# A fused Mamba and expert layer: the input norm of the next group moved from slots 13 and 14 to slots 3 to 5

**Profile.** One profiled execution on the slowest core, in us unless ns is written; L12 is line 12 of the kernel. 1 busy time (PEld: TensorE's weight loads), 2 busy tenths in 40 slices (PEclk: granted clock), 3 DMA queues, 4 the chain that ended last, 5 costly groups with the idle time before them and its releaser, 6 DMA issues.

```text
span 4945.0 us, 45551 instructions
## 1 busy us (share of the span) xinstructions
PE 4125.9 (83%) x13184; PEld 2397.2 (48%) x13184; DVE 4477.6 (91%) x5290; ACT 3561.6 (72%) x6434; POOL 3992.4 (81%) x2681
## 2 busy tenths in 40 slices
PE   3358888888888888888888888888888888888899
PEld 1125455455555455555455545455545545555555
DVE  4989999999999999999999999999999999999951
ACT  4667777777777777777787777788777777777653
POOL 3888888888888888888888888888888888888860
PEclk7669999999999999999999999999999999999999
DMA  4887778778778878778878778878777877777850
GB/s 137 177 170 166 161 170 176 167 165 170 162 166 176 173 161 173 165 163 172 175 162 173 164 160 174 175 167 171 163 162 170 178 168 166 165 161 164 174 111 9
DMA packets 262507, 801.34 MB, mean 162 GB/s; under 512 B 31264, under 2 KB 31536, under 8 KB 253552
## 3 DMA queue, kind: packets, MB, share of 16 engines
q0 software_dynamic: 156672, 604.05, 62.1%
q1 hardware_dynamic: 105584, 194.39, 13.4%
HBM read 176.52 MB, written 17.83 MB: 39 GB/s over the span
## 4 chain that ended last, share of the span: by engine, by line
DVE 26%; POOL 23%; issue 16%; ACT 12%; DMA 12%; PE 11%; SPq 0%; POOLq 0%; DVEq 0%; ACTq 0%
POOL hbuf L834 15%; DMA yacc<-hbuf 12%; DVE hbuf L712 11%; DVE dbu_ps L702 6%; DVE dtu L688 4%; PE f_ps L257 4%; ACT da L470 3%; POOL yacc L844 3%; PE r_ps L310 2%; PE r_ps L299 2%; DVE t_acc L670 2%; ACT dtu L590 2%; DVE dtu L751 2%; PE f_ps L291 1%; POOL o_n L867 1%
## 5 line engine op out<-in xcount | busy, mean ns | idle before, releaser
L834 POOL TENSOR_TENSOR hbuf<-hbuf,c_s 128x1024 f32<-128x1024 f32 x1024 | 2724.9, 2661 | 26.2 <-DVE hbuf L712 25.6
L712 DVE TENSOR_TENSOR_SCAN hbuf<-da,dbu_ps 128x512 f32<-128x512 f32 x2048 | 2377.6, 1201 | 181.8 <-DMA yacc<-hbuf 173.7
L470 ACT ACTIVATE da<-dt,vec 128x508 f32<-128x508 f32 x2048 | 1347.2, 708 | 22.2 <-DVE hbuf L712 21.3
L844 POOL DMA_DIRECT2D yacc<-hbuf x1024 | 907.0, 886 | 555.2 <-POOL hbuf L834 281.8
L257 PE MATMUL f_ps<-t_t,w_s 128*128 128x512 f32 x2048 | 1088.6, 667 | 297.3 <-DVE t_acc L670 273.4
L702 DVE TENSOR_TENSOR dbu_ps<-dtu,b_ps 128x512 f32<-128x512 f32 x2048 | 1315.6, 681 | 2.7 <-PE b_ps L252 0.7
L510 ACT ACTIVATE h<-f_ps,bn 128x512 f32<-128x512 f32 x1024 | 784.6, 769 | 678.5 <-PE f_ps L257 675.6
L291 PE MATMUL f_ps<-wo_s,h 128*128 128x256 f32 x4096 | 1041.8, 383 | 0.9 <-ACT h L510 0.9
L257 PE MATMUL f_ps<-h,w_s 128*128 128x512 f32 x2048 | 937.8, 595 | 27.9 <-DVE t_acc L670 27.1
L291 PEld LDWEIGHTS f_ps<-wo_s,h 128*128 128x128 f32 x4096 | 744.5, 192 | 195.8 <-issue 114.6
L257 PEld LDWEIGHTS f_ps<-t_t,w_s 128*128 128x128 f32 x2048 | 412.0, 208 | 809.4 <-issue 406.0
(11 more groups left out here) (87 smaller groups left out, 3390.3 us busy)
## 6 DMA issues: line engine op xcount, KB each, us to landing
yacc<-hbuf POOLq DMA_DIRECT2D x1024, 512.0 KB, 5.7
c_s<-c_hbm SPq DMA_DIRECT2D x512, 256.0 KB, 3.6
dt<-yacc POOLq DMA_DIRECT2D x32, 1024.0 KB, 10.0
dt<-zs POOLq DMA_DIRECT2D x32, 1024.0 KB, 10.1
x_in<-in_x SPq DMA_DIRECT2D x32, 512.0 KB, 6.0
t_acc<-in_x SPq DMA_DIRECT2D x32, 512.0 KB, 6.2
out_y<-t_acc SPq DMA_DIRECT2D x32, 512.0 KB, 5.8
w_s<-in_w SPq DMA_DIRECT2D x2, 2048.0 KB, 9.8
```

The costliest lines, as they stand in the source:

```text
L470: ins = act.activation(by_time(da[s % 2][:, d, :], 1), by_time(dt[par][:, d, :], 1), ACT.Exp, scale=a_neg[:, d, s:s + 1])
L712: dve.tensor_tensor_scan(hbuf[s % 2][:, c, :], da[s % 2][:, c, :], dbu_ps[:, c % 2, :], 0.0, ALU.mult, ALU.add).then_inc(scan_done, 1)
L834: pool.tensor_tensor(h, h, c, ALU.mult).then_inc(hp_done, 1)
L844: pool.dma_start(y, h, accum_op=ALU.add).then_inc(y_moved[half], 16)
```

**Timings so far.**

| what | value |
|---|---|
| time, median of 3 runs (lowest, highest) | 4946.81 us (4945.79, 4953.83) |
| profiled execution, its span | 4947.23 us, 4945.0 us |
| busy: VectorE (DVE), TensorE (PE), GpSimd (POOL), ScalarE (ACT) | 91%, 83%, 81%, 72% |
| granted clock of TensorE, mean | 0.94 |
| the chain that ended last | DVE 26%, POOL 23%, issue 16%, ACT 12%, DMA 12%, PE 11% |
| VectorE waits for moves of y, whole span | 173.7 us, 140 times |
| VectorE waits for the experts' third layer (PE L292) | 181.7 us, of which 142.3 after 4600 us and 39.1 from 400 to 4600 us |
| ScalarE in one body: sums and squares of x_in; the decay after them | 2106.31; 2110.26 |
| the load of x_in, from issue to landing | 6.0 us |

**Reference program.**

```python
# x = x + LN(mamba(LN_c(x)));  t = x as tokens;  t = t + experts(LN_t(t))
xz = xr @ W_in.T; xp, z = split(xz)                   # 256 -> 2 x 512
u = silu(causal_conv4(xp) + b_conv)
dt_raw, B, C = split(u @ W_xproj.T)                   # 16, 16, 16
dt = softplus(dt_raw @ W_dt.T + b_dt)
h = h * exp(dt * A) + dt * B * u;  y = (h * C).sum()  # over 128 steps of time, 16 states
y = (y + u * D_param) * silu(z) @ W_out.T             # then layer norm, gamma, beta, + x
w = softmax(mean_over_batch(LN_t(t)) @ Wr + br)       # 8 experts
y = sum_e w[e] * (relu(bn(relu(bn(x @ W1[e])) @ W2[e])) @ Wo[e] + bo[e])
```

**Patch.** The load of x_in for group k + 2 stands in slot 1 instead of slot 2. The statistics stand at the end of slot 3 of ScalarE instead of slot 13, and write to the other buffer of t_t, since the first is still read by the experts there. GpSimd's scale and bias stand in slot 4 instead of 14, ahead of the slot's product. The normalising stands in slot 5 instead of 14, behind the slot's first relu and ahead of the copy of the output projection.

```diff
@@ SyncE
-                    if s == 2 and project and not (isinstance(k, int) and k == NG - 2):
+                    if s == 1 and project and not (isinstance(k, int) and k == NG - 2):
                         sp.wait_ge(xt_ps, 2 * (k + 2))
                         sp.dma_start(tiled(x_in), x_rows(xv, k + 2)).then_inc(x_loaded, 16)
@@ ScalarE
                     expert_part(s, 0)
+                    if ahead and s == 5:
+                        normalise(LN_C, k + 2, x_in, x_in).then_inc(ln_out[LN_C], 1)
                     if mix and s == 5:
                         copy_out(0)
@@ ScalarE
-                    if ahead and s == 13:
+                    if ahead and s == 3:
                         act.wait_ge(x_loaded, 16 * (k + 3))
-                        statistics(LN_C, k + 2, x_in, t_t[par])
-                    if ahead and s == 14:
-                        normalise(LN_C, k + 2, x_in, x_in).then_inc(ln_out[LN_C], 1)
+                        statistics(LN_C, k + 2, x_in, t_t[1 - par])
@@ GpSimd
-                    if ahead and s == 14:
+                    if ahead and s == 4:
                         scale_and_bias(LN_C, k + 2)
```

**Estimate beforehand.** VectorE was taken to bound the kernel, idling about 7 us per group of some 150 us. 31 x 2.06 = 64 us, less 5 to 15 us given back, is about +52 us: 4999 us, range 4960 to 5017.

**After the run.** The edit hardly moved the run time (+0.45%).

| | before | after |
|---|---|---|
| time, median of 6 runs each (lowest, highest) | 4947.53 us (4944.10, 4953.83) | 4970.58 us (4962.85, 4974.40) |
| ratio, 95% interval | | 1.0045 (1.0034 to 1.0055) |
| profiled span | 4945.0 us | 4964.0 us |
| VectorE busy | 4477.6 us | 4427.0 us |
| TensorE's granted clock, mean | 0.94 | 0.946 |

The change makes the kernel 23 us slower, 0.45%. The forecast was 52 us slower.

The account below looks back on a forecast made before the run.

Parts of the forecast that it names:

- 2.06 us more of VectorE's wait in each body, 64 us: Normalising in slot 5 delays bc_row, so VectorE waits 2.06 us more there per group; 31 x 2.06 = 64 us.
- The forecast's other remark: GpSimd waits for ScalarE behind slot 5 too; its products and moves shift by 2 us, not absorbed by VectorE's later waits.
- What is taken away is hardly on the path: Slots 13 and 14: VectorE waits 1.43 us in slot 13 for a move of y; ScalarE idles behind the normalising anyway.
- 5 to 10 us of relief at VectorE's wait for the experts: VectorE's wait for the experts' third layer, about 39 us from 400 to 4600 us, shrinks by 5 to 10 us.
- took 12 us off its sum: Amount given back, subtracted from the 64 us; the prediction stated it as 5 to 15 us.
- this wait takes up the 2 us: Scale and bias in slot 4 delay GpSimd some 2 us, taken up by its wait for the output norm's squares in slot 6.
- The sums and squares land in idle time: About 4 us of ScalarE's sums and squares, moved to slot 3, fall in idle time of 3 to 5 us a slot.
- The load has time enough, it lands in 6 us: The load of x one slot earlier has time enough, since it lands in 6 us.

**Why the forecast had the direction right and the size wrong.**

**The main cause is the normalising of x in slot 5 of ScalarE.** The change costs 23 us. With the normalising alone put back to slot 14 and everything else of the change kept, the kernel took 4919.4 us, 25.7 us less than the kernel before timed beside it. So the place of the normalising is worth 49 us, and it turns a gain into a loss. It stands between a relu that has just waited for TensorE and the copy of the output projection, in a stretch of 15 us in which ScalarE has almost no idle time, so its 2.06 us delay all that follows.

**"2.06 us more of VectorE's wait in each body, 64 us": the delay came, in another place, and cost less.** The forecast put it at VectorE's wait for bc_row, ScalarE's copy of the projected rows in slot 6. That wait grew by only 0.33 us a body. The other 1.72 us came one slot earlier: TensorE waited 1.36 us for the delayed copy before the output projection, so the experts' third layer, next in its order, came later, and VectorE's wait for it went from 0.28 to 2.00 us. Being delayed there, VectorE had less left to wait at bc_row, and also at the experts a few slots later (0.81 to 0.37 us). With the normalising alone put back a body was 1.54 us shorter (146.28 against 147.82 us), not 2.06 us. The price over the whole kernel is 49 us, not 64, of which the prologue has 4.7 us (its end moves from 91.2 to 95.9 us). The forecast's other remark, that GpSimd waits for ScalarE in the same stretch and would be pushed as well, came true: its wait for the squares of the output norm is 120.0 us with the normalising in slot 5 and 74.2 us with it put back, and VectorE's waits for moves of y are 6.20 and 4.65 us a body.

**"What is taken away is hardly on the path": this is the step that failed.** The forecast named 5 to 10 us of relief at VectorE's wait for the experts, and took 12 us off its sum, because VectorE in slot 13 waits for a move of y and not for ScalarE. It looked at ScalarE's work alone and at VectorE's waits alone. The change also takes about 2 us of scale and bias off GpSimd in slot 14. With them in slot 4 (and the normalising in slot 14) the kernel took 4919.4 us, with them in slot 14 and only the load, sums and squares moved 4949.8 us: 30 us given back. In slot 4 they stand in front of GpSimd's wait for the squares of the output norm, which from 400 to 4600 us fell from 109.7 to 74.2 us. The forecast had seen that this wait takes up the 2 us, and had not counted that the same 2 us are then missing in slot 14, where no such wait takes them up.

**How the 30 us come about stays open.** That it is GpSimd's time that counts is suggested by 35.5 us less of its wait beside 30 us of time, but the same move in a pair of kernels in which VectorE's product of the routing weights was rewritten took 36.6 us off the wait and only 13.5 us off the time (4957.1 to 4943.6 us). In that pair VectorE's product of dtu and dt in slot 15 grew by 28.6 us in total (75.0 to 103.6 us), where in the first pair it grew by 1.5 us (73.2 to 74.7 us). That the worth of GpSimd's gain depends on where the two engines meet next is read from this, and not shown. ScalarE's wait for scale and bias in slot 14 (9.7 us, gone with them in slot 4) was not tested on its own.

**The tempting other reading falls.** In slot 14 VectorE's 128x16 product of the routing weights took 2.36 us with scale and bias there and 0.67 us without, which over 31 bodies is 52 us and more than enough. But with its first input taken from PSUM (other values, for the timing alone), so that it took 0.175 us, the kernel still needed 4950.2 us against 4949.8 us: the next large product with both inputs in SBUF grew from 73.2 to 120.8 us in total, and the waits for moves of y from 154.7 to 179.0 us.

**"The sums and squares land in idle time": right in the loop. "The load has time enough, it lands in 6 us": right, though it does not land in 6 us.** One slot earlier it took 12.2 us, and ScalarE still never waited for it in the loop. With only these two moved the kernel took 4949.8 us, ratio 1.001 (1.000 to 1.0019); its prologue ends at 92.7 us instead of 86.5 us, which is more than the whole 4.7 us.

**The prologue was not in the sum at all.** In the body before the first scan nothing runs beside the projection, and ScalarE's 4 us of sums, its 1.84 us of wait for GpSimd and its 2 us of normalising stand in front of the silu, all exposed. VectorE's first wait for bc_row went from 8.3 to 17.3 us. With the old places kept in that body alone the kernel took 4960.9 us, 7 to 10 us less, by which of the two times of the kernel before it is set against.

In sum: load, sums and squares +5 us, scale and bias -30 us, normalising +49 us, together +23 us. These are the steps of one chain of kernels from before to after, so they add up by construction, and each is the price beside the others as they stood. The 9.4 us by which the prologue is longer are contained in them. The forecast had 0 - 12 + 64 = +52 us: of the 29 us between, 18 are in what was given back, 15 in the price of the normalising, and the 5 us of the first step go the other way.

**What to carry to other kernels.**

Price a moved operation at both ends and on every engine that it touches: what an engine stops doing in a full stretch can be worth as much as what another starts doing in one, and the bound may be an engine that the profile shows idle 19% of the time. In a fixed order of instructions, work put right behind a wait is exposed, and work put in front of one is taken up; the delay then shows at whichever consumer comes first in the order. Look at the first body of a pipeline on its own, where what the steady state hides is laid bare. Two numbers that agree in one pair of kernels are not yet a mechanism: a second pair may part them.

**What the runs showed of the hardware.**

- A VectorE product with both inputs in SBUF that starts behind a running GpSimd product of 128x1024 values ends with it, however small it is: 128x16 values took 2.36 us or 0.67 us, by what GpSimd had left. With one input in PSUM the same shape took 0.174 to 0.176 us in all 32 uses, 30 of them beside the same GpSimd product. The Trainium skill, "SBUF — State Buffer", section "Who interferes with whom", says that a VectorE instruction with two SBUF inputs contends with a GpSimd instruction that reads SBUF, and that one with at most one SBUF input, outside the 2-port modes, does not; the trace agrees with both.
- Some hundredths of a microsecond decide it: in the kernel before, the same product took 0.17 us in ten bodies in which GpSimd's product started 0.00 to 0.01 us behind it, and 2.35 to 2.39 us in sixteen in which that one started 0.00 to 0.03 us ahead of it.
- A VectorE product of an f32 tensor in SBUF with a per-partition scalar, written to SBUF, was held too: its pair took a mean of 2.39 us. The same section names `tensor_scalar` among the operations that can enter a 2-port mode and then contend; the trace agrees that it contends, and doesn't show the mode.
- Such a hold counts as busy time in the profile. VectorE's busy time fell by 50.6 us while the kernel became slower, so a share of 91% was not 91% of work.
- Taking a hold away moved it: 63.9 us less in one product were 47.6 us more in a later one and 24.3 us more of waiting, and the time was the same within the noise (4949.8 and 4950.2 us).
